# V products one head pair later, second attention's weights one group earlier, four result places, zeros in the gates' tile

### What is the reference?

```python
xn = layernorm(x)                                  # x: 4 x 8192 x 1024, float32
x  = x + attn(xn) + ffn(xn)

def attn(xn):      # per segment of 2048 tokens, on every 4th token only: 512 tokens
    q, k, v = split(xi @ w_in.T + b_in)            # 16 heads of 64
    p = softmax(causal(q @ k.T / 8))
    return (p @ v) @ w_out.T + b_out               # zero on the other tokens

def ffn(xn):       # 8 experts of width 128, top 6 of 8, and a shared one of width 256
    w = top6(softmax(xn @ wr)), normalized
    h = silu(xn @ w1[e]) * (xn @ w2[e])            # all experts, weighted by w (0 if not chosen)
    return sum_e w[e] * h[e] @ w3[e] + silu(xn @ ws1) * (xn @ ws2) @ ws3
```

### What was edited?

In each attention the four V products of half 1 move from head pairs 1, 2, 3, 4 to head pairs 2, 3, 4, 4. The loads of the second attention's first weights (`att1`: one block of `Wqk` and half 0 of `Wv`; `att1b`: the next block of `Wqk`) are issued in group 4 and no longer in group 5. `res` has four places in place of three; a load still goes out two tiles ahead. The multiplication of the last two experts' results by their gates (`hg`, g, 3) moves behind the next group's first `uu` step. In the last group one more half tile of a down projection (`dh`, tile 25, half 0) runs ahead of the output projection. The tile `zero`, read by the warm-up matmuls, is now the first block of the gates' tile `G`.

```diff
-NRES = 3
+NRES = 4
...
     if hp == 0:
         yield ("v", seg, 0, 2)
-    elif hp <= 4:
-        yield ("v", seg, 1, hp - 1)
+    elif 2 <= hp <= 4:
+        yield ("v", seg, 1, hp - 2)
...
         yield ("v", seg, 0, 3)
+    if hp == 4:
+        yield ("v", seg, 1, 3)
     yield ("pt", seg, hp, 0)
...
     yield ("pt", seg, hp, 1)
-    if not early:
+    if 4 <= hp < 7:
         yield ("hg", g, hp - 4)
...
     yield ("ua", g + 1, "s0")
     yield ("uu", g + 1, "s0")
+    yield ("hg", g, 3)
     yield ("att_off",)
...
         yield ("ot", SEG_OF[g - 1], 7)
+        if last:
+            yield ("dh", n - 7, 0)
...
-        if g + 1 == ATT[1]:
+        if g == ATT[0] + 1:
             if e == 2:
                 yield ("w", "att1")
             elif e == 5:
                 yield ("w", "att1b")
...
-        zero = A(nc.sbuf_tensor("zero", [P, 512], BF16))
...
+        zero = G[:, 0, :]
```

### What does the profiler show before the change?

One profiled execution on the slowest core, in us unless ns is written; L12 is line 12 of the kernel. 1 busy time (PEld: TensorE's weight loads), 2 busy tenths in 40 slices (PEclk: granted clock), 3 DMA queues, 4 the chain that ended last, 5 costly groups with the idle time before them and its releaser, 6 DMA issues.

```text
span 655.8 us, 11713 instructions; the slowest of 8 cores (645.0 to 655.8 us)
## 1 busy us (share of the span) xinstructions
PE 617.5 (94%) x3818; PEld 300.2 (46%) x3818; DVE 324.3 (49%) x637; ACT 179.2 (27%) x313; POOL 96.7 (15%) x170
## 2 busy tenths in 40 slices
PE   8879999999995999999999999899599999899995
PEld 3534444444442555555444444344255555444442
DVE  5564554535343565657545352626267556642322
ACT  2131211111151545455001100224245455301110
POOL 4240222212011121000121021202022000011001
PEclk9999999999996999999999999989799999999998
DMA  9999966899159777800399049966766500054004
GB/s 185 202 188 218 213 222 148 181 220 226 61 125 181 134 167 165 133 1 1 93 225 169 29 102 277 154 114 132 171 151 146 108 1 1 1 179 143 1 29 164
DMA packets 48553, 87.93 MB, mean 134 GB/s; under 512 B 23904, under 2 KB 24048, under 8 KB 47472
## 3 DMA queue, kind: packets, MB, share of 16 engines
q0 software_dynamic: 24560, 69.29, 46.3%
q1 hardware_dynamic: 23936, 17.90, 14.8%
HBM read 87.70 MB, written 16.84 MB: 159 GB/s over the span
## 4 chain that ended last, share of the span: by engine, by line
PE 74%; DMA 13%; DVE 5%; issue 3%; ACT 2%; POOL 1%; DVEq 0%; SPq 0%; POOLq 0%; ACTq 0%
PE PS L844 31%; PE PS L868 17%; PE PS L889 8%; PE PS L901 5%; PE PS L876 4%; DMA Wv<-wv 4%; DMA Wgu<-wgu 3%; PE PS L936 2%; PE PS L920 2%; DMA Wqk<-x 2%; DMA out<-res 2%; PE PS L923 2%; DMA XN<-xn_tm 1%; DMA res<-x 1%; DVE nmx L1113 1%
## 5 line engine op out<-in xcount | busy, mean ns | idle before, releaser
L844 PE MATMUL PS<-XN,Wgu 128*128 128x512 bf16 x896 | 198.9, 379 | 5.5 <-DMA Wgu<-wgu 4.1
L844 PEld LDWEIGHTS PS<-XN,Wgu 128*128 128x128 bf16 x896 | 86.5, 98 | 106.5 <-issue 6.4
L868 PE MATMUL PS<-W,HT 128*128 128x512 bf16 x448 | 105.8, 379 | 0.0
L1169 ACT ACTIVATE sil<-PS 128x512 bf16<-128x512 f32 x62 | 37.0, 597 | 218.3 <-PE PS L844 201.9
L1210 ACT ACTIVATE Pb<-PS,nmx 128x128 bf16<-128x128 f32 (+3 forms) x128 | 58.8, 526 | 82.0 <-DVE nmx L1113 82.0
L1094 DVE TENSOR_TENSOR res<-PS,res 128x512 f32<-128x512 f32 x64 | 43.7, 690 | 70.0 <-PE PS L868 31.3
L868 PEld LDWEIGHTS PS<-W,HT 128*128 128x128 bf16 x448 | 43.0, 98 | 48.5
L1113 DVE TENSOR_REDUCE nmx<-PS 128x2 f32<-128x256 f32 (+1 forms) x64 | 50.9, 816 | 23.1 <-PE PS L923 23.1
L889 PE MATMUL PS<-XN,Wqk 128*128 128x512 bf16 x256 | 60.0, 380 | 0.0
L690 POOL TENSOR_TENSOR rs<-ve,mhalf 128x1 f32<-128x1 f32 x32 | 20.5, 639 | 200.1 <-DVE ve L988 200.1
L844 PE MATMUL PS<-XN,Wsh 128*128 128x512 bf16 (+1 forms) x224 | 48.7, 372 | 0.0
(11 more groups left out here) (102 smaller groups left out, 557.4 us busy)
## 6 DMA issues: line engine op xcount, KB each, us to landing
res<-x POOLq DMA_DIRECT2D x32, 512.0 KB, 7.4
out<-res POOLq DMA_DIRECT2D x31, 512.0 KB, 4.6
XF<-x POOLq DMA_DIRECT2D x24, 512.0 KB, 10.4
Wqk<-wqk POOLq DMA_DIRECT2D x16, 512.0 KB, 6.0
G<-gates SPq DMA_DIRECT2D x7, 1024.0 KB, 10.1
Wgu<-wgu POOLq DMA_DIRECT2D x8, 512.0 KB, 18.5
Wv<-wv POOLq DMA_DIRECT2D x4, 1024.0 KB, 14.5
W<-w POOLq DMA_DIRECT2D x1, 2560.0 KB, 33.6
```

What stands on the lines that cost most here:

```text
L844: ins = t_.matmul(PS[:, b, t0:512], w[:, ci, c0:c0 + P], xn[:, ci, t0:512], start=(ci == 0), stop=(ci == CI - 1))
L868: ins = t_.matmul(PS[:, b, :], h_of(g, u)[:, P * t:P * (t + 1)], W3[:, k, cols], start=(k == 0), stop=(k == 9 and not attended))
L1169: s.activation(out=sil[:, i % NSIL, :], in_=PS[:, BANK[step], :], func=AF.Silu).then_inc(a_sil, 1)
```

### How long did it take before?

| | |
|---|---|
| time, median of 3 runs | 654.76 us (654.26 to 656.0) |
| profiled execution | 657.37 us |
| span of its slowest core (core 2) | 655.8 us |
| spans of all cores | 645.0 to 655.8 us |
| granted TensorE clock, mean of core 2 | 0.982 |
| PE busy | 617.5 us (94%) |
| DVE / ACT / POOL busy | 324.3 / 179.2 / 96.7 us |
| chain that ended last, by engine | PE 74%, DMA 13%, DVE 5% |

### Faster or slower?

The edit saved 3.0% of the run time.

The changed kernel takes 635.78 us (median of 4 runs, 634.55 to 636.52) against 655.38 us for the kernel before, measured beside it: a ratio of 0.9695 (95% interval 0.9665 to 0.9726), or 19.6 us. The spans of the eight cores lie between 631.0 and 634.1 us, where they lay between 645.0 and 655.8. In some executions the cores of one die ran at a lower granted clock; the medians and ratios here are over the others, and a ratio need not be the quotient of two medians.

The account below looks back on a forecast made before the run. PE, busy 94% of the span, was taken as the bound, losing time to standstills and low clock after them. Core 2's gains summed to 23 to 25 us, the slowest core's to about 21, giving 633 us (range 628 to 640).

Parts of the forecast that it names:

- The product will come at about 211 us and the weights land at 206.5, so the wait goes entirely: First V product of half 1, moved one head pair later, in both attentions: its wait for Wv, 14.2 us, goes entirely.
- 14.2 us of wait and 4 to 5 us of clock: Gain at the V products of half 1: two waits for Wv, plus about 2 us of lower clock behind each.
- the sum: Core 2's expected gains from V wait, clock, group 5 and small moves added together: 23 to 25 us.
- The wait in group 5, about 4 us, on the slowest core only: Group 5: PE's 2.4 us wait for normalized tokens and slow matmuls after it go, with four places and weights moved out.
- The moved gate multiplication and the earlier half tile give 1 to 2 us: Gate multiplication behind the next group's first step and last group's earlier half tile: 1 to 2 us gained.
- The slowest core gains less than core 2's sum of 23 to 25 us, about 21 us: Whole kernel: other cores, within 5 us of core 2, lose only the V wait, so the slowest gains about 21 us.
- The way to be slower, that the earlier weights hold up group 4 or that the product is still too early: Group 4's tokens held up and later V half still too late: same waits at new places, about 658 us; chance 0.02.

### Why was the prediction right?

The prediction was 633 us (628 to 640), and 635.78 us were measured. The main cause: in the kernel before, the first V product of the second half of the weights came before those weights had landed. The matmul engine stood still for 10.8 to 14.3 us per core, in two waits, and ran the matmuls behind each wait at the lower of its two clock levels (eight in 3.57 us, otherwise 1.73). One head pair later the weights are there. With the V products moved alone the kernel took 638.59 us in place of 654.07; with all of the change but this move 652.98 us, a ratio of 0.9998 (0.9969 to 1.0028).

- **The product will come at about 211 us and the weights land at 206.5, so the wait goes entirely**: right. The product started at 212.02 us on that core, the weights landed about 6 us earlier, and no core waits for them in either attention.
- **14.2 us of wait and 4 to 5 us of clock**: right as the price of the wait. The steps from the start of that product to the next multiplication of probabilities by V (`av`) took 6.93 and 6.68 us behind the two waits and take 4.38 us now, so the clock cost 4.8 us. With the old order and the second half simply not loaded, so that nothing had to land, the mean attention of the eight cores fell from 130.1 to 121.0 us and from 129.8 to 121.4 us, 17.5 us together; on core 2, which the sum was made for, it was 10.0 and 9.3 us, 19.3 together, against 14.2 and 4.8. The full change keeps less of it, 15.9 us in the mean (to 122.0 and 122.1 us) and 16.7 on core 2. Most of the difference is a new wait that was not in the sum, 0.9 to 2.2 us per core. On core 2 a tile of tokens, loaded beside the weights, takes 15.22 us to come and is late for the vector engine, which has the scores' maxima to do behind it. With the second half not loaded the same tile takes 7.5 us and there is no such wait.
- **The wait in group 5, about 4 us, on the slowest core only**: right in kind, on the small side in the profiled execution, where groups 4 and 5 went from 129.3 to 123.6 us on that core and stayed at 123.6 on the seven others, within 0.2. The sum left out 1.4 us in which the expert matmuls waited for the vector engine behind the same late layer norm. The reason given, that the load into a result place waits for a store, is not the whole of it: with four places alone, that wait was gone and groups 4 and 5 were still 0.8 to 1.2 us long on five cores, on the slowest behind a load of 15.11 us. Nor is it one core's trouble: with the second half of the weights not loaded and three places, two other cores were 4.9 us long. Which of the two parts matters more, the fourth place or the weights' earlier load, could not be told apart.
- **The moved gate multiplication and the earlier half tile give 1 to 2 us**: too much. The half tile gives 0.7 to 0.8 us: the wait for the last attention output, 0.9 us, went, and the end from the last router on is that much shorter. No gain of the moved gate multiplication shows: the wait of the transposes behind its old place is 0.60 us in the first attention and 0.95 in the second on core 2, before and after. All waits of the transposes for the expert units fell from 2.9 to 2.6 us on that core, but they fell to 2.6 with the V products moved alone as well, and stayed at 2.8 to 2.9 with all of the change but that move.
- **The slowest core gains less than core 2's sum of 23 to 25 us, about 21 us**: it was 19.6 us. In the profiled executions core 2 lost 22.5 us and core 0, which had the shortest waits, 13.4; the time goes by whichever core is last. That core 2 came so near its sum is in part luck: 1.7 us too little for group 5 stood against a new wait of 2.2 us and a gate multiplication that gave nothing.
- **The way to be slower, that the earlier weights hold up group 4 or that the product is still too early**: neither happened. Groups 4 and 5 took at least 123.6 us before and take 123.6 to 123.8 now.

The Trainium skill, "TensorE: Matmul & The Clock Gate", section "HAM oscillation — how this bites in real kernels", says that a wait for a transfer can leave the matmuls that follow it at the lower clock, so that the wait costs more than its length. This case agrees: the granted clock was 0.73 in the 13 us around the wait and 0.88 in the 13 us after it, and 1.00 in both when nothing had to land.

### What carries over to other kernels?

When an engine waits for weights whose room has just come free, compare three numbers of the trace: when the load can start, how long it takes, and when the next place in the order comes; moving the consumer by one stage (a head pair, 13.3 us here) took away the wait for a 12.8 us load without any memory. Price a standstill of the matmul engine by a run that has nothing to wait for, not by the wait alone: here 17.5 us in the mean, where the two waits measured 10.8 to 14.3 by core. Such a run takes the transfer away too, so it is the most that can be had: 15.9 of the 17.5 us came back with the move. And ask what transfers the standstill was hiding, since they meet the work when it closes.

### What was not expected?

The standstill had been slack for the loads. The load of tokens issued beside the weights took 10.4 to 12.9 us on the eight cores before, and on core 2 PE stood still for 7.3 of its 12.9 us. With the product moved it takes 13.6 to 15.2 us, it became part of the chain by way of the vector engine's order of work, and the next head pair's loads come 10 us sooner (DMA share of core 2 from 209 to 222 us: 1.13, before 0.41). With the V products moved alone this cost two of eight cores about 3 to 4 us in the first attention (125.6 us, the others 121.5 to 122.9; the load took 16.8 and 16.9 us on those two). With the second half of the weights not loaded the same load took 7.0 to 8.4 us and held up nothing.

GpSimd's 20.4 us of waits for stores on core 2, the largest waits for a transfer on that engine, were worth nothing measurable: a fourth place ended them, and the time stayed at a ratio of 1.0004 (0.9975 to 1.0034).
